# Folding the image ahead of the row sums, half the column sums, a ninth weight buffer and fewer fill products in a two-layer spectral convolution

## The diff under test

- Layer 1's row sums: for 11 of the 16 units VectorE first makes the sum and the difference of the image's two halves (`Folded`, in a buffer of its own). Even and odd modes then need one product each over 128 rows, with 32 output rows in place of 64. ScalarE takes all squares of these units (the last one excepted).
- Column sums go with one table of cosines and sines to two halves of 64 output rows, and signs and swap are put into the turn that follows.
- The fills of the first mixing go from four for each of the last eight weight tiles to four in all; four stand new in the second.
- Tile 1's residual products stand between the first products of the inverse transform, in place of fills.
- The second mixing has nine weight buffers; two tiles are loaded among the pixel tiles instead of three, later.
- In the output, the first block of channels is copied three times straight from PSUM, without GpSimd; the first four banks are split by VectorE, later ones every fourth, and the addition follows one bank behind instead of two.
- Buffers are moved to make room.

```diff
 def row_of(kx, part):
 
-    return kx + part * (KX - 1)
+    return kx // 2 + (part * (KX // 2) if kx % 2 == 0 else KX + part * (KX // 2))
...
+    def tensor_folded(self, pe, n, folded, used):
+
+        if n >= self.BUFS:
+            pe.wait_ge(self.copied, n - self.BUFS + 1)
+        for parity in range(2):
+            folded.wait(pe, n, parity)
+            for a in range(2):
+                at, col = RP * a + RP // 2 * parity, RP // 2 * parity
+                mm = self.nc.tensor.matmul(self.pd(n)[at:at + RP // 2], self.k["rows_h"][:, col:col + RP // 2], folded.half(parity, a),
+                                           start=True, stop=True, skip_group_check=True)
+            mm.then_inc((used, self.summed)[parity], 1)
...
+    def __init__(self, nc, t, buffers, units, source):
+        self.nc, self.buffers, self.units, self.source = nc, buffers, units, source
+        self.made, self.used = t.sems("folded", 2), t.sem("fold_used")
+
+    def make(self, dve, n, parity, summed):
+
+        i = self.units.index(n)
+        x0, x1 = self.source(n)
+        if i and parity:
+            dve.wait_ge(summed, self.units[i - 1] + 1)
+        elif i:
+            dve.wait_ge(self.used, i)
+        self.nc.vector.tensor_tensor(self.buffers[:, parity], x0, x1, (ALU.add, ALU.subtract)[parity]).then_inc(self.made[parity], 1)
+
+    def wait(self, pe, n, parity):
+        pe.wait_ge(self.made[parity], self.units.index(n) + 1)
+
+    def half(self, parity, a):
+        n = self.buffers.shape[2] // 2
+        return self.buffers[:, parity, a * n:(a + 1) * n]
...
-PARTS = ((1, 2, 3, 4, 5, 6, 7, 8), (9, 10, 11, 12, 13, 14, 15, 16), (0,))
+PARTS = ((2, 4, 6, 8, 10, 12, 14, 16), (1, 3, 5, 7, 9, 11, 13, 15), (0,))
...
-def sum_columns(nc, lay, cs, u, tab, part, v):
-
-    kxs, last = PARTS[part], min(PARTS[part][0], 1)
-    for t in range(last + 1):
+def sum_columns(nc, cs, u, tab, part, v):
+
+    kxs = PARTS[part]
+    for t in range(1 + (kxs[0] > 0)):
         first = row_of(kxs[0], t)
-        mm = nc.tensor.matmul(cs[part][0:2 * lay.KYR], tab[:, v, t], u[v][:, first:first + len(kxs)].rearrange("p r c -> p (r c)"),
-                              start=(v == 0 and t == 0), stop=(v == V - 1 and t == last), skip_group_check=True)
+        mm = nc.tensor.matmul(cs[part][C * t:C * (t + 1)], tab[:, v], u[v][:, first:first + len(kxs)].rearrange("p r c -> p (r c)"),
+                              start=(v == 0), stop=(v == V - 1), skip_group_check=True)
     return mm
...
-            if self.filler is not None and r >= self.lay.KY // 2:
-                for _ in range(4):
-                    nc.tensor.matmul(self.banks[:, n % self.PY, KSLOTS * C:], self.k["ident"][:], self.filler[:, KSLOTS * C:],
-                                     start=False, stop=False, skip_group_check=True)
+            for _ in range(self.fills[r]):
+                nc.tensor.matmul(self.banks[:, n % self.PY, KSLOTS * C:], self.filler[:, 0:P], self.filler[:, KSLOTS * C:],
+                                 start=False, stop=False, skip_group_check=True)
...
-            if self.table is not None:
-                src = self.region(g, ab).rearrange("p (s k c) -> p c s k", s=1, c=C)
-                to = self.table[:].rearrange("q (c s r) -> q c s r", c=C, s=SPLITS)[:, :, :, ab * KX + KGROUP[g]:ab * KX + KGROUP[g + 1]]
+            if self.table is not None and piece == 0:
+                src = self.region(g, ab).rearrange("p (s k c) -> p c s k", s=1, c=C)[:, first:last]
+                to = self.table.rearrange("q (c s r) -> q c s r", c=last - first, s=SPLITS)[:, :, :, ab * KX + KGROUP[g]:ab * KX + KGROUP[g + 1]]
                 copy(to, src.broadcast_to(to.shape)).then_inc(kept, 1)
...
-    mix = Mix(nc, L0, t, "m0", k, *mix_args, G.y, banks, weights0, spectrum0, True, (C,), G.table, x[:, 0].rearrange("p j w -> p (j w)"))
+    mix = Mix(nc, L0, t, "m0", k, *mix_args, G.y, banks, weights0, spectrum0, True, (C,), x[:, 0].rearrange("p j w -> p (j w)"),
+              (0,) * 12 + (1, 2, 1, 0), G.table[:])
...
-    W1_AT = {2 * QT + 2: 0, 3 * QT + 3: 1, 3 * QT + 5: 2}
+    W1_AT = {3 * QT + 3: 0, 3 * QT + 5: 1}
+    folds_at = {2 * QT + 2 * i - 1: i for i in range(QT)}
     units_at = {2 * QT + 2 * i + 1: i for i in range(QT)}
...
+    def squares_of(n, scalar):
+
+        mine = range(UG) if n in folded.units and n < UNITS - 1 else range(0, UG, 2)
+        return [i for i in range(UG) if (i in mine) == scalar]
...
+    folded = Folded(nc, t, folds, [n for n in range(UNITS) if n < QT or n % 3 == 0],
+                    lambda n: [x[:, place(n)[1]:place(n)[1] + UC, j, place(n)[0] * P:(place(n)[0] + 1) * P] for j in range(J)])
...
             if n in W1_AT:
-                if W1_AT[n] == 0:
-                    G.all_done(sync)
                 weights.load(sync, W1_AT[n])
-            if n == 2 * QT + 4:
+            if n == 2 * QT + 2:
                 sync.dma_start(cols_w1, d["cols_w1"]).then_inc(cols_in, 16)
         sync.wait_ge(pixels, TILES)
-        for r in range(len(W1_AT), weights.early):
+        for r in range(len(W1_AT), weights.early - 1):
             weights.load(sync, r)
+        sync.wait_ge(F.summed, UNITS)
+        weights.load(sync, weights.early - 1)
...
-            F.tensor(pe, n, lambda a, j: x[:, c + UC // 2 * a:c + UC // 2 * (a + 1), j, v * P:(v + 1) * P])
+            if n in folded.units:
+                F.tensor_folded(pe, n, folded, folded.used)
+            else:
+                F.tensor(pe, n, lambda a, j: x[:, c + UC // 2 * a:c + UC // 2 * (a + 1), j, v * P:(v + 1) * P])
...
         for m in range(G.FIRST):
             G.tensor(pe, m)
-            fill(2, P)
+            if m < G.FIRST - J * PAIRS:
+                fill(2, P)
+            else:
+                residual(1, (m - G.FIRST + J * PAIRS,))
         for n in range(TILES):
-            if n:
+            if n >= 2:
...
-        def unit(n):
+        def copy_rows(n):
             F.ready_to_copy(act, n)
             nc.scalar.activation(rows[:, n % 2], F.pd(n), ACT.Copy).then_inc(F.copied, 1)
+
+        def square(n, part):
             half_image(act, n)
-            for i in range(0, UG, 2):
-                count = UG // 2 * n + i // 2
+            for count, i in list(enumerate(squares_of(n, True), squares_before(n, True)))[part]:
...
             if n in units_at:
-                unit(units_at[n])
+                copy_rows(units_at[n])
+                square(units_at[n], slice(0, 2))
+            elif n - 1 in units_at:
+                square(units_at[n - 1], slice(2, UG))
         for n in units_after:
-            unit(n)
-        act.wait_ge(squared_a, UNITS * UG // 2)
-        act.wait_ge(squared_d, UNITS * UG // 2)
+            copy_rows(n)
+            square(n - 1, slice(2, UG))
+            square(n, slice(0, 2))
...
+        def fold(n, parity):
+            half_image(dve, n)
+            folded.make(dve, n, parity, F.summed)
...
+            if n in folds_at:
+                fold(folds_at[n], 0)
+                fold(folds_at[n], 1)
         for n in units_after:
+            if n + 1 in folded.units:
+                fold(n + 1, 0)
+                fold(n + 1, 1)
             unit(n)
...
-    LEAD = 2
-    mix = Mix(nc, L1, t, "m1", k, *mix_args, y, banks, weights, spectrum1, False, (PG // 2 * GCW, C))
+    LEAD = 1
+    mix = Mix(nc, L1, t, "m1", k, *mix_args, y, banks, weights, spectrum1, False, (repeats.shape[2] // (SPLITS * IR), C),
+              x[:, 0].rearrange("p j w -> p (j w)"), (0,) * 13 + (1,) * 4, repeats[:, 0])
...
-    by_dve = [m % 3 == 0 for m in range(BANKS)]
+    by_dve = [m < PG or m % PG == 2 for m in range(BANKS)]
...
     def tensor(pe):
         def columns(m):
-            pe.wait_ge(columns_of_y.repeated, m * GCW // columns_of_y.BLOCK + 1)
+            if m * GCW < columns_of_y.BLOCK:
+                mix.wait_kept(pe, 0)
+            else:
+                mix.wait_kept(pe, 1)
+                pe.wait_ge(columns_of_y.repeated, m * GCW // columns_of_y.BLOCK)
...
-        for b in range(columns_of_y.SLOTS - 1):
-            if b in (0, 1):
-                mix.wait_kept(pool, b)
+        mix.wait_kept(pool, 1)
+        for b in range(1, columns_of_y.SLOTS - 1):
             columns_of_y.repeat(b)
...
+        with Tiles(nc, "folds", Inverse.WIDE * C * QW + 2 * S) as p:
+            folds = p.sb("folds", [P, 2, C // 8, P])
...
+            first_set = p.sb("yh0", [P, SET_OF], F32R)
+            of_u = p.sb("w", [P, 2, S])
+            second_set = p.sb("yh1", [P, SET_OF], F32R)
+            xw1 = [p.sb(f"xw{n}", [P, SIGNS * KX * PAIR]) for n in range(SET - 1)] + [xw_last]
+            sets1 = [first_set, second_set], [p.sb(f"yl{n}", [P, SET_OF], F32R) for n in range(Mix.PY)]
...
-        weights1 = Weights(t, "w1", slots(ring1[:, 2:5], ring1[:, 0:2], ring1[:, 5:7], of_u), d["w1"], ring1.shape[1])
```

(74 more changed lines are left out.)

89 lines of the change are left out of this document (52 added, 37 removed).

## The computation

```python
def _L0_conv_ref(X, W_res, b_res, fw0, fw1):           # X: (8, 256, 256, 64)
    res = X @ W_res + b_res
    X_ft = jnp.fft.rfft2(jnp.transpose(X, (0, 3, 1, 2)), s=(r, r), norm='ortho')
    top = jnp.einsum('bixy,ioxy->boxy', X_ft[:, :, :modes, :modes], w0)      # modes = 16
    bot = jnp.einsum('bixy,ioxy->boxy', X_ft[:, :, r - modes:, :modes], w1)
    ...                                                # out_ft is zero elsewhere
    Xo = jnp.fft.irfft2(out_ft, s=(r, r), norm='ortho')
    return jax.nn.silu(jnp.transpose(Xo, (0, 2, 3, 1)) + res)

def _L1_conv_ref(X, kernel_re, kernel_im):             # as above with 32 x 17 modes,
    ...                                                # neither residual nor silu

x = x + _L0_conv_ref(_gn(x), ...)                      # _gn: group norm, 32 groups
x = x + _L1_conv_ref(_gn(x), ...)
```

## Baseline

| what | before |
|---|---|
| median of 3 runs | 366.18 us |
| the profiled execution | 367.87 us, span 366.1 us, slowest of 8 cores (358.7 to 366.1) |
| busy, share of the span | TensorE 83%, VectorE 51%, ScalarE 49%, GpSimd 17% |
| DMA | 86.47 MB, mean 236 GB/s; 305 to 327 GB/s in slices 8 to 11 of 40 (73 to 110 us) |
| idle of TensorE ahead of the residual products (L901) | 1.2 us, released by the DMA of `xt` |
| copy of a unit's row sums (L939, ScalarE), tiles and units, 189 to 262 us | 599 ns each |
| the output, 321 to 366 us | VectorE busy 36.76 of 45.0 us, DMA share 0.97, 340 GB/s |

### Its profile

The page is one execution under the profiler, slowest core; times in us unless marked ns, Lnnn a source line. Parts: engine busy times, 40 slices in busy tenths (PEclk is TensorE's granted clock), DMA queues, the critical chain, the costliest instruction groups (busy, mean ns, idle before and its releaser), DMA issues.

```text
span 366.1 us, 7383 instructions; the slowest of 8 cores (358.7 to 366.1 us)
## 1 busy us (share of the span) xinstructions
PE 303.2 (83%) x2984; PEld 215.0 (59%) x2984; DVE 188.5 (51%) x420; ACT 177.6 (49%) x335; POOL 61.9 (17%) x91
## 2 busy tenths in 40 slices
PE   0777788878799989999989999999975677877980
PEld 0222223358688789999857776633575566645650
DVE  0223333254220785676646556676372212699991
ACT  1566676243110785656455555577341112777640
POOL 0000500110000302222000000000110001999840
PEclk9999999978899998999999999999998866598665
DMA  7999999989994005766484368291069970399997
GB/s 163 311 344 343 340 346 346 345 307 305 327 314 160 3 0 174 195 209 190 155 307 172 116 232 285 87 320 56 7 256 328 334 232 4 134 379 357 337 348 282
DMA packets 17774, 86.47 MB, mean 236 GB/s; under 512 B 2432, under 2 KB 3148, under 8 KB 11468
## 3 DMA queue, kind: packets, MB, share of 16 engines
q1 hardware_dynamic: 16704, 85.25, 69.2%
q10 hardware_dynamic: 1036, 0.74, 0.9%
HBM read 69.20 MB, written 16.78 MB: 235 GB/s over the span
## 4 chain that ended last, share of the span: by engine, by line
PE 58%; DVE 14%; DMA 13%; issue 6%; SPq 6%; POOL 1%; ACT 1%; DVEq 0%; ACTq 0%; POOLq 0%
PE k_banks L901 14%; PE k_banks L608 12%; DMA k_x<-in_x 11%; PE k_banks L203 8%; DVE k_x L1125 6%; SPq L415 5%; PE k_banks L812 4%; PE k_banks L313 4%; PE k_banks L596 3%; DVE p_g L799 3%; PE k_banks L212 3%; PE k_banks L1076 3%; PE k_banks L581 2%; DMA p_xt<-in_xt 2%; PE k_banks L785 2%
## 5 line engine op out<-in xcount | busy, mean ns | idle before, releaser
L203 PE MATMUL k_banks<-k_x,k_rows_h 128*64 128x512 f32 x256 | 64.6, 629 | 20.8 <-DMA k_x<-in_x 20.8
L901 PE MATMUL k_banks<-k_wscaled,p_xt 128*128 128x128 f32 x512 | 64.4, 280 | 1.2 <-DMA p_xt<-in_xt 1.2
L901 PEld LDWEIGHTS k_banks<-k_wscaled,p_xt 128*128 128x128 f32 x512 | 61.5, 195 | 3.6 <-issue 2.9
L1003 DVE TENSOR_TENSOR k_x<-k_x,k_banks 128x1024 f32<-128x1024 f32 x32 | 39.1, 1221 | 39.6 <-ACT k_banks L957 39.6
L957 ACT ACTIVATE k_banks<-k_banks 128x1024 f32<-128x1024 f32 x32 | 32.3, 1008 | 38.9 <-PE k_banks L812 38.9
L203 PEld LDWEIGHTS k_banks<-k_x,k_rows_h 128*64 128x64 f32 x256 | 16.3, 141 | 49.2 <-issue 34.0
L468 ACT ACTIVATE first_squares<-k_x 128x1024 bf16<-128x1024 f32 x32 | 33.5, 1048 | 18.5 <-DMA k_x<-in_x 18.5
L1125 DVE TENSOR_TENSOR k_x<-k_x,k_banks 128x1024 f32<-128x1024 f32 x32 | 37.7, 1216 | 3.3 <-PE k_banks L1076 3.1
L1076 PE MATMUL k_banks<-p_g,k_inv_h 102*128 102x512 f32 x64 | 29.6, 555 | 7.8 <-DVE k_x L1125 6.7
L484 DVE COPY w_rows<-k_banks 128x512 f32<-128x512 f32 x16 | 11.1, 692 | 45.2 <-PE k_banks L203 45.2
L608 PE MATMUL k_banks<-w_ring,m_xw_xw 128*32 128x128 f32 (+1 forms) x540 | 22.1, 311 | 9.0 <-issue 7.2
(11 more groups left out here) (109 smaller groups left out, 415.0 us busy)
## 6 DMA issues: line engine op xcount, KB each, us to landing
w_ring<-in_w SPq DMA_DIRECT2D x27, 1024.0 KB, 12.4
k_x<-in_x SPq DMA_DIRECT2D x16, 1024.0 KB, 30.7
p_xt<-in_xt SPq DMA_DIRECT2D x32, 512.0 KB, 3.7
out<-k_x SPq DMA_DIRECT2D x32, 512.0 KB, 4.5
late_ring<-in_w SPq DMA_DIRECT2D x4, 1024.0 KB, 13.6
m_w<-in_w SPq DMA_DIRECT2D x2, 1024.0 KB, 10.5
first_raw_sel<-in_sel ACTq DMA_DIRECT2D x1, 310.0 KB
f_cols<-in_cols_w SPq DMA_DIRECT2D x1, 170.0 KB, 6.8
```

Source lines behind the costliest of these rows:

```text
L203: mm = self.nc.tensor.matmul(self.pd(n)[RP * a:RP * (a + 1)], self.k["rows_h"][:, j * RP:(j + 1) * RP], src(a, j), start=(j == 0), stop=(j ...
L901: nc.tensor.matmul(by_column[:, :, 2 * i:2 * i + 2], xt[:, slot(n), (i * J + j) * P:(i * J + j + 1) * P], k["wscaled"][:].rearrange("p (o ...
L1003: nc.vector.tensor_tensor(here, here, z[:, n % 2].rearrange("p j (c w) -> p j c w", w=WB), ALU.add).then_inc(added, 1)
```

## A guess before measuring

The prediction took the kernel to be bound by different things in turn, added gains stage by stage to 22 us, and took 20 because gains can be lost in the next wait: 346 us, range 337 to 356.

## Timing with the edit

Faster: a run takes 3.2% less time than it did.

The changed kernel takes 354.06 us (median of four runs, 351.91 to 356.52) against 365.68 us before (median of four): a ratio of 0.9683, 95% interval 0.9598 to 0.9768, 11.6 us faster. The profiled execution took 351.91 us, the fastest of the four, with spans of 340.4 to 350.0 us on the eight cores.

The account below looks back on a forecast made before the run.

Parts of the forecast that it names:

- the folds: Units among the tiles: row sums from 1.87 us to 0.95 us, eight units saving 7 us, ScalarE taking back 1: 6 us.
- the column sums: Before the second mixing: sums of 3.56 us and those before them halve, 2.5 us; ahead of the first, hidden behind weights.
- five other terms: The fills 6 us, tile 1's residual 2, the first weights' place 1, the ninth buffer 3, the start of the output 2.5.
- the forecast loss of 1 us: Eight last units: ScalarE gets 22 squares and 8 copies, 22.6 us for the 20 us they last now: minus 1 us.
- The fills: First mixing: 32 fills become 4, some 10 us less work; weights at about 310 GB/s then set the end: 6 us.
- Tile 1's residual: After the first mixing: tile 1's residual, 2.89 us in the chain, goes behind the banks: 2 us.
- The slower ending that had been feared: Pixel tiles: TensorE's clock stays at half, 2.6 us tiles take about 4.5 for a dozen: about 372 us, chance slower 0.05.
- The first weights' place in the queue: Ahead of the tiles: the first weights no longer stand ahead of tiles, an idle 1.2 us: 1 us.
- The ninth buffer: Second mixing, where TensorE waits for weights: a ninth place lets a load of 3.1 us start earlier: 3 us.
- The start of the output: Ahead of the first output: skipping GpSimd's first repeat and split gains 2.5 us.

## Looking back

### Why the direction was right and the size was not

The forecast was faster, 346 us with a range of 337 to 356; 354.06 us lies in it, near its slow end. Forecast were 20 us, measured 11.6. The direction was right for two of its reasons, the folds and the column sums. That the time still lies in the range is partly luck: five other terms, 14.5 us of the forecast, brought at most about 3, and the column sums twice their term.

**Main cause of the gain: the folds and the column sums.** Without the folds the changed kernel took 358.87 us instead of 354.06, 4.8 us more. With every product of the column sums issued twice, it took 358.79 us, 4.7 us more; that gives them about the time they took before (TensorE is busy with them, on most cores, 7.5 and 7.6 us in the two layers before, 4.1 and 4.7 after, 7.7 and 8.0 when issued twice). Each of these differences is uncertain by about 3 us (an estimate from the intervals). Undone one after the other, the parts add up: without folds 358.87 us, with the old fills and eight weight buffers as well 362.05, with the column sums issued twice as well 367.60, which is 4.8, 3.2 and 5.6 us; the rest of the change takes about 2 us back, as the kernel before took 365.50 us beside this last run.

**The folds: right among the tiles.** The forecast had 0.95 us for a unit's row sums, and a gain of 6 us among the tiles less 1 us in the tail, the eight units behind the last tile; 0.99 us were measured, and 4.8 us for the whole. The Trainium skill, page "TensorEngine Tiling (Array Packing)", section "Available Configurations", lists four tiles for 128 x 32; the trace agrees, with 0.99 us for eight instructions that took 1.87 us at 64 output rows. In the tail ScalarE and VectorE were forecast to set the pace. They are busy some 23.6 of 27 us there, but the slowest core's chain is on TensorE from 224.8 to 238.7 us, with 1.87 us for a plain unit and 1.26 and 1.51 for folded ones, in the latter of which TensorE's weight load waits 0.39 us for the second fold; only from 239.2 to 246.4 us is it on VectorE, with the last folds (2.33 us), squares and copies. The same page of the Trainium skill, section "PSUM Bottleneck", says of a fourfold speedup of TensorE that the copy out of PSUM may become the limit after it; here the folds and squares weigh more than such copies (0.6 us each on ScalarE). On the mean core the forecast loss of 1 us was a gain of 1.4 us up to the last turn of a unit's sums, of which 0.8 are lost again ahead of the second mixing.

**The column sums: mis-sized.** Forecast were 2.5 us from the second layer and nothing from the first, where the weights were to hide them. With folds, fills and ninth buffer undone, issuing them twice moved the time from 362.05 to 367.60 us, 5.6 us. On the mean core 1.8 us were there at the end of the first mixing, in which these two kernels have the old fills; 5.7 us were there at the start of the second mixing. With the new fills only 1.0 us is seen at the end of the first mixing: the weights do hide most, but not all. The chains of waits of before and after show the first layer's sums:

```profile
65.80 5.45 PE k_banks L313 x14
...
72.00 1.98 PE k_banks L313 x6
```

```profile
65.90 2.88 PE k_banks L355 x13
...
69.54 1.06 PE k_banks L355 x5
```

Each layer has 20 products before and after, with a median of 592 ns; they take about half the time together because they overlap more. In the second layer the forecast started from one piece of 3.56 us on the chain, where 7.17 us stood.

**The fills: mechanism right, size off.** It was said that with fewer fills the arrival of weights would set the first mixing's end, and that 6 us come of it. The chain runs for 17.86 us through the load of a weight tile there, with the DMA engines busy throughout, so the first part holds. But with the old 32 fills back the last product of the mixing starts at 116.2 us instead of 112.9, 3.3 us, and the whole took 354.78 us, 0.7 us more. With three microseconds less of column sums ahead of it, TensorE gets to the fills earlier; that part of them then stands in time in which it would wait for weights is likely, not shown. Old fills and eight buffers put back together in a kernel without folds cost 3.2 us. What the fills alone are worth, between 0 and 3 us, isn't settled.

**Tile 1's residual: forecast 2 us, a loss of about 1.** Its 2.89 us did leave the slowest core's chain, but the products of tile 2 took 3.78 us instead of 1.84. The 2.89 us were an exception, too: on the seven other cores tile 1's products took 1.84 us before, while after the change tile 2's took 3.55 to 3.79 us on seven of eight cores. From the first tile's addition to the fourth's the mean core needs 8.1 us before and 9.3 after, and 9.0 to 9.6 in the six other kernels that have the new order. Windows of the slowest core before, over the residual products of tile 1 and then of tile 2, and after, with the stretch ahead of tile 2's products and, in the last row, these:

```profile
137.00:140.00 3.00, 3.00 (x18) 3.00 (x18) 1.82 (x2) 1.15 (x2) 0.66 (x2) 0.63 0.55 175
140.00:143.00 3.00, 3.00 (x26) 2.77 (x25) 1.43 (x2) 1.60 (x2) 0.66 (x2) 1.00 0.50 124
```

```profile
129.00:131.00 2.00, 0.96 (x9) 0.76 (x8) 2.00 (x4) 1.41 (x3) 0.00 (x0) 1.00 0.00 0
131.00:134.00 3.00, 2.71 (x12) 2.17 (x12) 1.14 (x2) 2.05 (x3) 0.70 (x3) 0.67 0.31 106
134.00:138.00 4.00, 3.73 (x17) 3.73 (x18) 2.54 (x4) 1.07 (x2) 0.62 (x2) 0.50 0.51 182
```

The granted clock (the third number from the end) is 0.50, the lower level of 1.2 GHz, for the whole of tile 2's products; it fell in the window ahead of them (0.67), after one in which TensorE was busy 0.96 of 2.00 us. The Trainium skill, page "TensorE: Matmul & The Clock Gate", Part 1, says that a monitor sets the array's clock to half or full by how busy it has been; this trace agrees, 0.50 behind the idle time. The clock took more than the order had saved; the slowest core, with its 2.89 us before, hides that: there the gain is 4.3 us ahead of the tiles and 4.2 us at tile 3. That the new order is the cause is read from the traces, as no run undid it alone. The slower ending that had been feared, a dozen tiles at half clock, was one tile.

**The first weights' place in the queue: forecast 1 us, gain none.** TensorE stood idle for 1.2 us ahead of the residual products before, and 1.3 us after, 0.9 us of it again for their input. The load of that input still stands in the chain, for 8.40 us from 209.2 us on, before for 7.66 us from 181.1 us on. No run undid this part alone.

**The ninth buffer: forecast 3 us.** With eight buffers instead of nine the kernel took 354.31 us, 0.25 us more. The second mixing's length varies by 3 us between runs that have the same code in it, so a worth of a microsecond or two would not be seen.

**The start of the output: forecast 2.5 us, gain none.** GpSimd's copy of the first block and its first split did leave the chain, but its copy of the second block stands there now, 0.89 us from 292.83 us on. In the timeline of the changed kernel around the first addition (start, length, engine, line):

```profile
290.81 0.56 DVE L683 CAST p_repeats<-k_banks 102x60 fp32r<-102x60 f32 x4 [0.71 <-PE k_banks L630]
...
291.52 0.69 PE L1151 MATMUL k_banks<-k_inv_w,p_repeats 102*102 102x256 f32 x4 [0.78 <-DVE p_repeats L683]
...
292.83 4.27 POOL L766 CAST p_repeats<-p_y 102x408 fp32r<-102x408 f32 x5 [39.91 <-DVE p_y L689]
...
293.86 1.15 PE L1151 MATMUL k_banks<-k_inv_w,p_repeats 102*102 102x256 f32 x4 [1.65 <-POOL p_repeats L766]
...
294.80 1.06 PE L1165 MATMUL k_banks<-p_g,k_inv_h 102*128 102x512 f32 x2
...
295.90 1.22 DVE L1213 TENSOR_TENSOR k_x<-k_x,k_banks 128x1024 f32<-128x1024 f32 x1 [1.57 <-PE k_banks L1165]
```

and before:

```profile
308.75 1.74 DVE L641 CAST p_y<-k_banks 102x20 fp32r<-102x20 f32 x8 [0.72 <-PE k_banks L581]
...
310.23 1.18 PE L1062 MATMUL k_banks<-k_inv_w,p_repeats 102*102 102x256 f32 x4 [1.55 <-POOL p_repeats L718]
...
313.74 1.22 DVE L1125 TENSOR_TENSOR k_x<-k_x,k_banks 128x1024 f32<-128x1024 f32 x1 [1.31 <-PE k_banks L1076]
```

The first products (L1151) come 0.71 us after the first copy instead of 1.48 us. But on TensorE the second block's products stand ahead of the first pixel products (L1165), and they wait for GpSimd's copy of that block, which comes 2.02 us after the first copy. The first addition follows after 5.09 us, before after 4.99. No run changed this order; it is read from the two timelines.

The chain of before has an addition first at 320.95 us, because it lists only what the end waited for; the first one started at 313.7 us. From which row the 2.5 us were taken isn't said in the forecast.

### What to carry to other kernels

A stage bounded by one engine pays for work taken from it only until the next limit: products of 32 output rows halved the time of a unit as calculated, and behind the last tile VectorE, which makes their operands, took over part of the chain. Where a stage waits for a transfer, ask what stood ahead of it and what its gain hides: two savings ahead of the same wait don't add up. And where products are moved to close a gap, look whether the engine is then idle in another place, as the clock of the products behind it may fall.

### What the runs showed of the hardware that was not expected

- Short idle stretches cost a whole tile at the lower clock: 16 residual products in 3.78 us at 0.50, and the next tile's in 1.84 us. Before, the stretch of 1.23 us ahead of the first tile's pixel products did so on one core of eight (2.89 us); with tile 1's products moved ahead of it, seven of eight cores took 3.55 to 3.79 us.
- Four fills in the second mixing go with a clock of 1.00 at its end (282 to 290 us; before 0.71 from 296 to 308 us), on the eight cores 0.79 to 1.00 in its last 8 us (before 0.57 to 0.95). The output then starts at a low clock all the same, 0.50 to 0.60 in the 9 us from the first addition on (before 0.50 to 0.65). Windows of the changed kernel's slowest core:

```profile
282.00:290.20 8.20, 6.90 (x172) 5.24 (x166) 0.49 (x1) 0.44 (x1) 0.00 (x0) 1.00 0.16 57
...
296.00:305.00 9.00, 8.55 (x25) 6.13 (x24) 8.74 (x9) 6.57 (x11) 6.98 (x8) 0.50 0.68 272
```

- The second mixing, whose weights come at 296 to 336 GB/s, lasted 34.8 to 37.9 us on the mean core in four kernels that have the same code there, and 33.3 to 36.4 us on the cores of one execution.
